# Products of zeros on TensorE in the waits of a four-layer attention and feed-forward kernel

**Profiler page.** The page is one execution under the profiler, slowest core; times in us unless marked ns, Lnnn a source line. Parts: engine busy times, 40 slices in busy tenths (PEclk is TensorE's granted clock), DMA queues, the critical chain, the costliest instruction groups (busy, mean ns, idle before and its releaser), DMA issues. The chain is left out here.

```text
span 1181.5 us, 19383 instructions
## 1 busy us (share of the span) xinstructions
PE 979.9 (83%) x5986; PEld 798.6 (68%) x5986; DVE 780.5 (66%) x2061; ACT 562.9 (48%) x1332; POOL 327.7 (28%) x329
## 2 busy tenths in 40 slices
PE   4798989896999672689999999999986756697697
PEld 4687978785899351668787787878775344344576
DVE  4475756576333538887887878788787676674433
ACT  1353645452232210466766767676674422564233
POOL 3022221304364003253352425335210300010252
PEclk8799998999799895699999999999998777678699
DMA  6001010001120016000010000001000601400120
GB/s 199 19 1 45 0 44 0 0 1 32 37 63 18 5 45 197 27 28 27 28 53 27 27 27 27 27 27 44 0 1 1 110 6 58 102 23 1 40 64 22
DMA packets 43479, 44.35 MB, mean 38 GB/s; under 512 B 5906, under 2 KB 39442, under 8 KB 43026
## 3 DMA queue, kind: packets, MB, share of 16 engines
q1 hardware_dynamic: 43430, 43.72, 13.2%
HBM read 38.30 MB, written 3.83 MB: 36 GB/s over the span
## 5 line engine op out<-in xcount | busy, mean ns | idle before, releaser
L1611 POOL TENSOR_TENSOR sb_late_hrs<-sb_late_hve,sb_mhalf 128x4 f32<-128x4 f32 x56 | 57.2, 1021 | 189.8 <-DVE sb_late_hve L1491 189.2
L1320 ACT ACTIVATE sb_late_qxn<-ps,sb_late_hnb,sb_late_hrs 128x128 f32<-128x128 f32 x224 | 84.5, 465 | 39.8 <-POOL sb_late_hnb L1612 39.8
L196 PE MATMUL ps<-sb_ident,sb_prob 128*128 128x128 f32 x640 | 90.2, 282 | 13.3 <-DVE sb_prob L185 12.8
L185 DVE TENSOR_SCALAR sb_prob<-sb_prob,sb_rinv 128x512 f32<-128x512 f32 (+1 forms) x192 | 98.7, 555 | 3.4
L1352 ACT ACTIVATE sb_prob<-ps,sb_bias 128x512 f32<-128x512 f32 (+1 forms) x128 | 73.2, 579 | 54.9 <-DVE sb_bias L1498 54.9
L196 PEld LDWEIGHTS ps<-sb_ident,sb_prob 128*128 128x128 f32 x640 | 77.3, 146 | 21.5 <-issue 9.5
L100 POOL TENSOR_TENSOR sb_rstd<-sb_veps,sb_mhalf 128x4 f32<-128x4 f32 x9 | 9.1, 1009 | 253.1 <-DVE sb_veps L91 253.1
L433 ACT ACTIVATE sb_l_probTa<-ps 128x512 fp32r<-128x512 f32 x64 | 34.8, 595 | 73.0 <-PE ps L196 73.0
L1179 PE MATMUL ps<-sb_late_kT,sb_late_qxT 128*128 128x512 f32 x128 | 62.7, 612 | 7.6 <-ACT sb_prob L1352 6.2
L1497 DVE TENSOR_REDUCE sb_nmax<-ps 128x2 f32<-128x512 f32 (+1 forms) x64 | 60.9, 952 | 5.8 <-PE ps L1179 5.3
L219 PE MATMUL ps<-sb_late_probT,sb_late_v 128*128 128x256 f32 x256 | 62.0, 386 | 0.7 <-ACT sb_late_outb L1369 0.7
(11 more groups left out here) (372 smaller groups left out, 2976.3 us busy)
## 6 DMA issues: line engine op xcount, KB each, us to landing
sb_wo<-in_l_wproj SPq DMA_DIRECT2D x16, 256.0 KB, 2.8
sb_l0f_gu<-in_l_gu SPq DMA_DIRECT2D x10, 352.0 KB, 3.1
sb_l_kst<-l_k_scratch SPq DMA_DIRECT2D x8, 400.0 KB
sb_l3f_gu<-in_l_gu SPq DMA_DIRECT2D x9, 256.0 KB, 2.8
sb_wq<-in_l_wq SPq DMA_DIRECT2D x4, 512.0 KB, 4.0
sb_wo<-in_l_wo SPq DMA_DIRECT2D x4, 512.0 KB, 3.6
sb_wq<-in_l_wq SPq DMA_DIRECT2D x8, 256.0 KB, 3.0
sb_wq<-in_l_wqx SPq DMA_DIRECT2D x8, 256.0 KB, 3.1
```

The lines of the kernel that those rows point to most:

```text
L185: last = e.tensor_scalar(m.prob[:, u % 2, t, 0:kc * P], m.prob[:, u % 2, t, 0:kc * P], m.rinv[:, u % 2, t:t + 1], None, ALU.mult)
L196: last = e.transpose(m.ps[:, 4 + k // 2, at:at + P], m.prob[:, u % 2, t, k * P:(k + 1) * P], m.ident[:, :])
L1320: last = e.activation(m.rows[:, j % 2, i * P:(i + 1) * P], m.ps[:, bank_of(f, first), i * P:(i + 1) * P], ACT.Identity, scale=m.hrs[:, j, ...
L1611: ch(e.tensor_tensor(m.hrs[:, j, :], m.hve[:, j, :], m.mhalf[:, 0:4], ALU.pow))
```

**Old kernel.**

- time, median of three runs: 1172.64 us (1172.13 to 1172.75)
- profiled execution, its own time: 1183.27 us
- profiled execution, span from first to last instruction: 1181.5 us
- mean granted TensorE clock over the span: 0.898 of full
- TensorE busy: 979.9 us, 83% of the span
- VectorE busy: 780.5 us, 66%
- ScalarE busy: 562.9 us, 48%
- GpSimd busy: 327.7 us, 28%

**Computes.**

```python
# x: (2, 256, 256) f32, ctx: (2, 512, 256) f32
# layer 0: h = layernorm(x); 16 query heads of 128, 4 key heads, rms-normed q and k; softmax(q k^T) v Wo
#          h = layernorm(x); routed feed-forward, 8 experts (top 2) and a shared one, hidden 176
# layer 1: h = layernorm(x); attention straight on h and ctx;       small routed feed-forward of 256
# layer 2: 16 heads of 128 against ctx and, in groups of 8, against the rows themselves, all in quantised form
#          third feed-forward: act_quant(h) @ ternary gate/up (1,024 wide), silu, Hadamard transform,
#          act_quant, @ ternary down
# layer 3: 16 heads of width 16, q and projections on fake-quantised rows
#          routed feed-forward, 8 experts (top 2) and a shared one, hidden 128
```

**Patch.** A new function issues a given number of products of zeros (128x128 by 128x512, bf16) into a bank of PSUM that nothing else holds at that place. Calls of it stand at the heads of all stages but the constants, in the third feed-forward, and at the head and the end of the 16-wide-head attention. Two waits move as well: one of the third feed-forward's (`l3_wT_out`) goes three lines up, and in layer 3 `l3_v_out` is waited for ahead of the first scores. Each call comes ahead of the wait or the work that follows it in TensorE's order.

```diff
@@ -131,6 +131,12 @@
         last = e.matmul(m.ps[:, b, :], m.zeros[:, 0:P], m.zeros[:, :], start=False, stop=True,
                         skip_group_check=True)
     last.then_inc(m.y_done, 1)
+
+
+def pe_stay_awake(e, m, count, bank=0):
+
+    for _ in range(count):
+        e.matmul(m.ps[:, bank, :], m.zeros[:, 0:P], m.zeros[:, :], start=True, stop=True)
 
 
 def y_tile(m, t):
@@ -381,14 +387,18 @@
                 keys_values(K_BANK[b], m.wk, b)
             for b in range(2):
                 keys_values(V_BANK[b], m.wv, b)
+            pe_stay_awake(e, m, 34)
             e.wait_ge(m.ident_in, 16)
             for b in range(2):
                 turn_keys(0, b)
+            pe_stay_awake(e, m, 6)
             e.wait_ge(m.l0_kT_low, 2)
             pe_turn(e, m, n_norm, m.xn, lambda t: (m.norm_out, NT * n_norm + t + 1))
+            pe_stay_awake(e, m, 5)
             pe_open_y(e, m)
             e.wait_ge(m.l0_x_low, 1)
             first_query(0)
+            pe_stay_awake(e, m, 7, 5)
             query_squares(0, 0)
             with e.Fori(0, G - 1) as g:
                 group(g, False)
@@ -725,7 +735,9 @@
 
         @block.tensor
         def _(e):
+            pe_stay_awake(e, m, 20)
             pe_turn(e, m, n_norm, m.xn, lambda t: (m.norm_out, NT * n_norm + t + 1))
+            pe_stay_awake(e, m, 5)
             pe_open_y(e, m)
             e.wait_ge(m.moe_x_out, DC * (k_stage + 1))
             e.wait_ge(m.moe_route, 16 * (k_stage + 1))
@@ -890,7 +902,9 @@
 
         @block.tensor
         def _(e):
+            pe_stay_awake(e, m, 20)
             pe_turn(e, m, n_norm, m.xn, lambda t: (m.norm_out, NT * n_norm + t + 1))
+            pe_stay_awake(e, m, 4)
             pe_open_y(e, m)
             e.wait_ge(m.turned_out, DC * (turn_of(n_norm) + 1))
             for t in range(NT):
@@ -898,6 +912,7 @@
                     last = e.matmul(m.ps[:, 2 + t, :], m.xnT[:, c, t * P:(t + 1) * P],
                                     m.ctxT[:, c, t // 2 * SC:(t // 2 + 1) * SC], start=(c == 0), stop=(c == DC - 1))
                 last.then_inc(m.l1_s, 1)
+            pe_stay_awake(e, m, 18, 6)
             for t in range(NT):
                 e.wait_ge(m.l1_p, t + 1)
                 if t >= 2:
@@ -1126,7 +1143,9 @@
 
         @block.tensor
         def _(e):
+            pe_stay_awake(e, m, 46)
             pe_turn(e, m, n_norm, m.xn2, lambda t: (m.norm_out, NT * (n_norm + 1) + t + 1))
+            pe_stay_awake(e, m, 36)
             pe_open_y(e, m)
 
             def fill(g, f, first=False):
@@ -1279,6 +1298,7 @@
                     out_of(g + 1, V0)
                     fill(g + 1, QX1)
                 else:
+                    pe_stay_awake(e, m, 12, 2)
                     project(g, n0, 3)
 
             e.wait_ge(m.l2_qs, 1)
@@ -1286,13 +1306,19 @@
             e.wait_ge(m.l2_xq, 1)
             fill(0, Q0, True)
             fill(0, Q1, True)
+            pe_stay_awake(e, m, 14, 7)
             e.wait_ge(m.l2_xq, 2)
             fill(0, K0, True)
+            pe_stay_awake(e, m, 8, 7)
             turn_rows(0, Q0, True)
+            pe_stay_awake(e, m, 6, 7)
             turn_rows(0, Q1, True)
+            pe_stay_awake(e, m, 6, 7)
             e.wait_ge(m.l2_xq, 3)
             fill(0, V0, True)
+            pe_stay_awake(e, m, 10, 7)
             turn_rows(0, K0, True)
+            pe_stay_awake(e, m, 4, 7)
             e.wait_ge(m.l2_qxs, 1)
             e.wait_ge(m.l2_xq, 4)
             out_of(0, K0)
@@ -1704,20 +1730,23 @@
             for t in range(NT):
                 last = e.matmul(m.ps[:, 0, t * P:(t + 1) * P], m.ones[:, :], m.diag[:, t, :], start=True, stop=True)
             last.then_inc(m.l2f_row, 1)
+            e.wait_ge(m.l3_wT_out, 2)
+            pe_stay_awake(e, m, 4, 1)
             e.wait_ge(m.turned_out, DC * (turn_of(n_norm) + 1))
             e.wait_ge(m.l2f_wt, 3)
             e.wait_ge(m.l2f_arow, 1)
-            e.wait_ge(m.l3_wT_out, 2)
             for j in range(IC):
                 if j in (1, 2):
                     e.wait_ge(m.l3_k_lo, 2 * j)
                 if j >= 3:
+                    pe_stay_awake(e, m, 4, 1)
                     e.wait_ge(m.l2f_u, j - 2)
                 for i in range(2):
                     for c in range(DC):
                         last = e.matmul(m.ps[:, 2 + j % 3 * 2 + i, :], m.wt[i][:, c * L2_I + j * P:c * L2_I + (j + 1) * P],
                                         m.xiT[:, c, :], start=(c == 0), stop=(c == DC - 1))
                     last.then_inc(m.l2f_gu, 1)
+            pe_stay_awake(e, m, 14)
             pe_open_y(e, m)
             e.wait_ge(m.l2f_h, 16)
             e.wait_ge(m.l2f_u, IC)
@@ -1731,6 +1760,7 @@
                     last.then_inc(m.l2f_hp, 1)
                 if s >= 1:
                     t = s - 1
+                    pe_stay_awake(e, m, (34, 0, 14, 12)[t], 6)
                     e.wait_ge(m.l2f_yi, t + 1)
                     if t >= 1:
                         e.wait_ge(m.l2f_yiT, t)
@@ -1738,6 +1768,7 @@
                         last = e.transpose(m.ps[:, 6 + j // 4, (j % 4) * P:(j % 4 + 1) * P],
                                            m.yi[:, t % 2, j * P:(j + 1) * P], m.ident[:, :])
                     last.then_inc(m.l2f_yT, 1)
+                    pe_stay_awake(e, m, 4, 2 + t % 2 * 2)
                     e.wait_ge(m.l2f_yiT, t + 1)
                     for j in range(IC):
                         last = e.matmul(y_tile(m, t), m.yiT[:, t % 2, j * P:(j + 1) * P],
@@ -1936,14 +1967,18 @@
                                     m.wkv3[:, c, D:2 * D], start=(c == 0), stop=(c == DC - 1))
             last.then_inc(m.l3_v, 1)
             pe_turn(e, m, n_norm, m.xn2, lambda t: (m.l3_xfq, t + 1))
+            pe_stay_awake(e, m, 5)
             e.wait_ge(m.turned_out, DC * (turn_of(n_norm) + 1))
             for o in range(DC):
                 for c in range(DC):
                     last = e.matmul(m.ps[:, 2 + o, :], m.w3T[:, 0, c * D + o * P:c * D + (o + 1) * P], m.xnT[:, c, :],
                                     start=(c == 0), stop=(c == DC - 1))
                 last.then_inc(m.l3_q, 1)
+            pe_stay_awake(e, m, 8)
             e.wait_ge(m.l3_q_lo, 2)
             e.wait_ge(m.l3_par, 96)
+            e.wait_ge(m.l3_v_out, 1)
+            pe_stay_awake(e, m, 12, L3_O)
 
             def score_tile(n, par, t):
                 _, _, b, slot = pair_of(n)
@@ -2011,12 +2046,14 @@
                                        m.ident[:, :])
                 return last
 
-            for n in range(2):
-                for par in (1, 0):
-                    scores(n, par)
-            e.wait_ge(m.l3_v_out, 1)
+            for par in (1, 0):
+                scores(0, par)
+            pe_stay_awake(e, m, 10, L3_O)
+            for par in (1, 0):
+                scores(1, par)
             e.wait_ge(m.l3_zero, 2)
             turn_max(0)
+            pe_stay_awake(e, m, 4, L3_O)
             for n in range(L3_PAIRS):
                 q = n // 2
                 beside = n + 2 if n + 2 < L3_PAIRS else None
@@ -2038,11 +2075,13 @@
                 turn_out(hq, (2, 3))
             e.wait_ge(m.l3_oe, 8)
             turn_out(HQ - 1, range(NT)).then_inc(m.l3_o3, 1)
+            pe_stay_awake(e, m, 22, L3_O)
             for t in range(NT):
                 e.wait_ge(m.l3_xfq, NT + t + 1)
                 for c in range(DC):
                     last = e.transpose(m.ps[:, 6 + c, t * P:(t + 1) * P], m.xn2[:, t, c * P:(c + 1) * P], m.ident[:, :])
             last.then_inc(m.l3_oT, 1)
+            pe_stay_awake(e, m, 5, 2)
             e.wait_ge(m.l3_oT_out, 2)
             for t in range(NT):
                 for c in range(DC):
```

**Outcome.** The changed kernel took 1163.23 us in the median of 14 runs (1154.12 to 1173.09), the kernel before 1175.72 us in the median of 14 runs beside it (1172.13 to 1182.66). The two medians lie 12.5 us apart (a ratio of 0.9894). On the 1172.64 us of the first three runs that is 1157 us, a gain of 15.6 us where 26 us had been forecast.

A forecast was written before the change was run, and what follows sets the result against it. TensorE was taken to bound most of the kernel, except at stage heads, where it waits for the norm and VectorE. A 30 us gain less 4 us of overrun gave 1172.6 - 26 = 1146 us, range 1130 to 1163 us.

The forecast's parts named there:

- the direction: Whole kernel: forecast faster, with chances of 0.92 for faster, 0.03 for within 0.2% and 0.05 for slower.
- The zeros fit their waits, and overrun costs 4 us: All stages: about 490 zeros, some 105 us, nearly all in waits; those running past their wait give back about 4 us.
- The feared case: Zeros at half clock: the first stage's 34 last 14.5 us, overrun delays work some 25 us, 1198 us; slower 0.05.
- The real products shrink by about 50 us, and 60% of that reaches the end: Outside layer 0's loop: 125 us of busy half-clock time shrink by about 50 us; 60%, 30 us, counted as gain.
- The first stage gives 6 us: Layer 0 attention, outside its loop: most of the shrinkage reaches the end, about 6 us of the 30 us.
- The two routed feed-forwards give 9 us: Routed feed-forwards of layers 0 and 3: most of the shrinkage reaches the end, 9 us of the 30 us.
- The 16-wide-head attention gives 9 us: Layer 3 attention: most of its loop's shrinkage reaches the end (TensorE busy 18.71 of 20 us, clock 0.66), 9 us.
- In much of the third feed-forward little reaches the end: Third feed-forward: in much of it, as where VectorE is the limit, little of the shrinkage was to reach the end.
- The two over-sized terms: The routed feed-forwards and the 16-wide-head attention, forecast to gain 9 us each.
- "elsewhere": All stages other than the first stage, the routed feed-forwards and the 16-wide-head attention: 6 us of the 30 us gain.

The follow-up runs named there:

- The two series of times: The changed kernel against the kernel before: 14 runs, ratio 0.9867 from the fast executions; then the same kernel unaltered in four later runs, 1155.88 us, ratio 0.9814.

**Why the prediction was right about the direction and too large by ten microseconds.**

The main cause: products of zeros keep TensorE busy in its waits, and that keeps its granted clock at full for the real products behind them. With all 490 products in place but cut from 512 to 8 columns, the mean clock was 0.902 and the kernel took 0.9988 of the time before (0.9959 to 1.0016); with the full ones the clock was 0.951 to 0.978 and the time 0.9867 (0.9832 to 0.9902). The two moved waits alone gave 0.9981 (0.9960 to 1.0002), so by the interval they carry 0.4% at most. Whether it is the time or the columns of the products that counts was not told apart, since both were cut together. The step of the forecast that was mis-sized is the share of the time saved on TensorE's real products that reaches the end: 60% was forecast, and the traces average about 40%. The Trainium skill, TensorE: Matmul & The Clock Gate, section "What's actually happening", says that the throttled clock is the default and that activity releases it; the stage heads agree (0.50 at 20 to 40 us before, 1.00 after), the loop of the last attention does not quite, as told below.

Point by point:

- *The zeros fit their waits, and overrun costs 4 us.* Nearly right. In the first stage 34 of them were forecast at 7.2 us for a wait of 7.33 us, and the transposes behind started at 24.89 us instead of 25.01. The feared case, zeros at half clock that run past their wait, did come at one place, the head of the layer 2 attention: TensorE stood idle for 3.33 us ahead of them, the clock fell, and the 46 zeros took 12.89 us.

```profile
434.26 12.89 PE L139 MATMUL ps<-sb_zeros 128*128 128x512 bf16 x46 [3.33 <-PEq L973]
446.99 1.04 PE L113 MATMUL ps<-sb_ident,sb_xn 128*128 128x128 f32 x8
```

  VectorE had written the last normed rows at 446.59 us, 0.4 us before, and its own wait for the transposed rows was 1.53 us in place of 0.85. These 0.7 us came back at once, since the two operations behind the wait took 1.99 us in place of 2.66. The same group took 12.87 and 12.94 us in two more traces. At full clock zeros ran past their wait as well: at the head of the layer 0 routed feed-forward the transposes began 2.21 us after GpSimd had begun the inverse root, in place of 1.51, but they ended after 3.25 us in place of 3.48. No overrun that cost time was found, so the 4 us for it were too much.
- *The real products shrink by about 50 us, and 60% of that reaches the end.* The first half is right, the second is the step that failed in size. Without the added products TensorE was busy for 979.9, 966.0 and 968.2 us in three traces of kernels without full zeros and for 921.4 and 916.8 us in two of the changed kernel, 52 us less on the average. Of these the stages gained some 21 us (the sum is below), 40%. The terms that follow say where the rest stayed.
- *The first stage gives 6 us.* Between 3 and 6: over the traces it took 269.7, 270.5 and 273.1 us with its zeros and 274.6 to 276.1 without (here and below the kernel with products of eight columns counts as one without), 4.6 us less on the average. Its loop still falls to half clock in places, 21.6 to 32.8 us in all.
- *The two routed feed-forwards give 9 us.* This is a term that was too large. They gave 2.8 us in layer 3 (78.1, 77.9 and 79.1 against 81.0 to 81.3) and about 1.3 us in layer 0, where single traces scatter by more (96.1 to 97.2 us against 96.3 to 99.2). TensorE's busy time there was counted as if it bounded the head. The part up to the first hidden tile did get shorter in layer 3: VectorE began that tile 12.8 us after the start of the inverse root in place of 15.7, which is nearly all that the stage gained. But behind the first gate and up products TensorE waits for the routing. In the changed kernel those twelve products end sooner, and TensorE then waits 3.91 us for the first hidden tile; before, it waited 2.67 us:

```profile
1083.92 0.27 PE L156 MATMUL ps<-sb_l3f_gua,sb_l3f_xnb 128*128 128x256 f32 x1
1088.10 0.33 PE L767 MATMUL ps<-sb_ident,sb_l3f_h 128*128 128x128 f32 x1 [3.91 <-DVE sb_l3f_h L863]
1088.18 0.36 PE L156 MATMUL ps<-sb_l3f_gua,sb_l3f_xna 128*128 128x256 f32 x1
...
1088.71 0.41 PE L156 MATMUL ps<-sb_l3f_gua,sb_l3f_xna 128*128 128x256 f32 x1
```

  The routing on VectorE, up to 1085.85 us, and behind it a table load of 1.28 us on ScalarE fill that time, whatever TensorE does. ScalarE's line reads

```profile
1085.93 1.28 ACT L820 ACT_TABLE_LOAD   x1 [3.02 <-DVE sb_comb L661]
```

  and the new wait, which has no zeros in it, makes the clock fall again: the product at 1088.71 takes 0.41 us where such a product took 0.27 just before the wait.
- *The 16-wide-head attention gives 9 us.* This is the other term that was too large. The forecast took the half-clock time in its loop for a consequence of the gaps ahead of it. In the first pair of traces the stage went from 107.6 to 103.1 us, but the same code varied by as much: 98.7 us in a second trace of the changed kernel, and 101.9 to 109.3 us in five traces without its zeros. In the first pair the one long fall at its head and in its first passes shrank from about 20 to 10 us and the one at its end went, but a second fall in the loop stayed in one trace of the changed kernel (1024 to 1037 us) and was missing in the other, as it was missing in two of the five without zeros. With only this stage changed the kernel took 1.0033 of the time before (0.9998 to 1.0069). No more than about 3 us can be claimed for it on the average, and by the medians even its sign is open.
- *In much of the third feed-forward little reaches the end.* Wrong. VectorE's busy share was read as a bound. With only this stage changed the kernel gained 7.8 us (ratio 0.9934, 0.9907 to 0.9960), since VectorE was waiting for TensorE for 6.7 us in the gate and up products alone, and for 3.5 us after the change. Without full zeros the stage took 72.3 and 73.7 us in two traces and 75.1 and 75.2 us in two more, so the traces average 6.3 us for the zeros. The same reading held in the layer 2 attention, where VectorE was busy for 18.91 of 20 us: 45 of its 49 us at half clock went, for about 1 us. There VectorE really is the chain: from its first normed tile to the first statistics of a product (`sb_late_hst`), in the kernel before

```profile
453.24 4.62 DVE L94 TENSOR_SCALAR sb_xn<-sb_xn,sb_mv,sb_rstd 128x256 f32<-128x256 f32 x4 [1.12 <-POOL sb_rstd L100]
...
473.26 0.89 DVE L1479 BATCH_NORM_STATS2 sb_late_hst<-ps 128x6 f32<-128x128 f32 x4
```

  and in the changed kernel

```profile
441.96 4.63 DVE L94 TENSOR_SCALAR sb_xn<-sb_xn,sb_mv,sb_rstd 128x256 f32<-128x256 f32 x4 [1.12 <-POOL sb_rstd L100]
...
462.00 0.89 DVE L1505 BATCH_NORM_STATS2 sb_late_hst<-ps 128x6 f32<-128x128 f32 x4
```

  it takes 20.02 and 20.04 us, at half and at full clock alike. Busy share did not tell the two stages apart; the waits of VectorE did.
- *The sum.* Averaged over all traces with and without the zeros of a stage, the gains are 4.6 us in the first stage, 1.3 in the layer 0 feed-forward, 1.3 and 0.5 in the two stages of layer 1, 1.0 in the layer 2 attention, 6.3 in the third feed-forward, 3.0 in the 16-wide-head attention and 2.8 in the last stage, some 21 us in all. The two series of times gave 15.6 us (12.5 by the medians) and 22 us. The forecast had 26 net. The two over-sized terms were 18 together and brought about 7; the third feed-forward, somewhere in the 6 "elsewhere", brought 6 to 8 by itself, and the 4 us for overruns were hardly paid. That the total came near is in part luck: two terms too large met one too small.

The Trainium skill, TensorE: Matmul & The Clock Gate, section "Terms", prices the throttled time at that time multiplied by one minus the ratio of the clocks, so half a microsecond for each one at half clock. The traces differ: 0.2 us came back for each in the stages with TensorE in the chain, and 0.03 to 0.04 in the layer 2 attention (45 us for 1.6), since TensorE was busy for only part of that time and others bounded part of the rest.

**What to carry to other kernels.**

Read the granted clock stage by stage, and fill the waits ahead of half-clock stretches with work that really occupies TensorE; eight columns did nothing. Price the gain by which engine ends each wait, not by busy shares: in this kernel half-clock time in a chain that passes through TensorE was worth about a fifth of itself, and under a continuous VectorE nearly nothing. Where the granted clock varies between executions of the same code, a pair of traces can show twice the gain of the medians, so more than one trace is needed before a stage is credited.

**What the runs showed of the hardware that was not expected.**

TensorE stayed at half clock for over 25 us while it was busy for 90 to 100% of the time, in the loop of 16-wide heads (products of 50 rows, 32-column outputs and 128x128 transposes; 0.50 from 1019 to 1044 us with only that stage changed). Falls in this loop began behind short waits of about a microsecond, such as the one of 1.08 us for VectorE at 1022.23 us in the first trace of the changed kernel, but a wait of 0.79 us at the same place in the second trace brought none. In the third feed-forward waits of 1.07 us had a fall behind them in the kernel before and none in the kernel with the moved waits alone. What decides was not tried. Otherwise products whose operands are all zeros held the clock: in the third feed-forward half-clock time went from 37.6 us to 0.0.
